# First layer of a graph network stack: features stored by partition, six adjacency stages, values in four parts

## The chip, the cores and the metric

The kernel runs on one core of a Trainium2 chip. The metric is the device time of one execution in microseconds (us). The core has a matrix engine (TensorE, in rows PE, its weight loads PEld), a vector engine (VectorE, DVE), a scalar engine (ScalarE, ACT), GpSimd (POOL), a sequencer that issues transfers (SyncE, SP), and 16 DMA engines that all queues share. ScalarE has a transfer queue of its own as well. PSUM, where TensorE writes, has 8 banks of 512 columns (float32).

## The reference

2048 tokens of 128 features go through four pairs of a graph layer and a feed-forward block, each added to x after a layer norm. The change is in the first graph layer alone:

```
x, adj            # (2048, 128) float32, (2048, 2048) int32 of 0 and 1
xn  = (x - mean) / sqrt(var + 1e-5)
x   = x + (adj @ (xn @ W.T)) / degree + b      # degree: row sums of adj
```

The rest (a Mamba2 block, three attention layers over the same adjacency, a gated, a top-k and a tropical feed-forward block) follows and reads x and the same mask.

## The kernel before

**Tiles.** T = 16 tiles of P = 128 tokens; NB = 4 blocks of TB = 4 tiles, 512 tokens each. x, xn are [128, 16, 128]. The transposed adjacency comes as 16 tiles of 128 x 2048 int32 (1 MB each) through a ring of four stages `stage_adj` in an arena that later layers reuse. VectorE casts each into the bf16 `mask` (`cast`, L1371), which all graph layers use.

**Loads.** SP issues x (L363, the DRAM rows in their own order, so that a partition gathers 16 pieces of 512 bytes), W0T and b0, then tiles 4 to 15 of the adjacency (L369), each as soon as `mask_ready` says that its stage was cast, then 49 loads of weights of all layers (L348). ScalarE's queue issues tiles 0 to 3 (L1066).

**Norm.** VectorE: `bn_stats` for 16 tiles (L1346), `bn_aggr` (L1354), a reciprocal root with ScalarE's Sqrt (L1070), then xn for 11 tiles (L1362), while ScalarE makes the other 5 (L1074). TensorE transposes 16 tiles (`norm_transposes`, L549) into banks 0 to 3, ScalarE copies the banks to XT (L1077).

**Values.** TensorE multiplies the 16 tiles with W0T into banks 4 to 7 (L567). To get float32 accuracy from bf16 matmuls, the value is written as a sum of three bf16 parts in XP0: ScalarE rounds it (L1081), VectorE subtracts that (L1376), ScalarE rounds the remainder (L1083), VectorE subtracts again (L1380) and sets the column of ones (L1381) that yields the degree. These run over all 2048 columns at a time. VectorE's order: norm, cast 0 to 3, L1376, cast 4 and 5, L1380, L1381, cast 6 to 8, the addition of b0 to x (L1386), cast 9 to 15.

**Gathering.** `gather(half, i, jt)` (L573) adds tile jt's share to the 128 output rows i in bank i, 385 columns. For the first 8 output tiles TensorE goes through jt as the mask comes in; all 8 banks are used, four of which held the values before. Then the second 8, bank by bank, 128 matmuls, while VectorE reads each bank out (L1393 to L1396).

Of the kernel before, what the change touches and what calls it, by code (L numbers as in the profile page):

```python
# [12 lines left out]
P = 128  # L13
# [24 lines left out]
def build(nc, ins, out):  # L38
    with ExitStack() as ctx:
# [77 lines left out]

        x_loaded = sem("x_loaded"); w_loaded = sem("w_loaded"); w0_loaded = sem("w0_loaded")
        adj_in = [sem(f"adj_in{i}") for i in range(4)]  # L120
        mask_ready = sem("mask_ready"); consts = sem("consts")
        var_ready = sem("var_ready"); sqrt_ready = sem("sqrt_ready")
        xn_ready = sem("xn_ready"); xn_act = sem("xn_act"); shift_ready = sem("shift_ready"); xnT_ps = sem("xnT_ps"); xnT_ready = sem("xnT_ready")
# [15 lines left out]
            return v.unsqueeze(len(v.shape)).broadcast_to(list(v.shape) + [n])  # L139

        stage_adj = lay(4, N, fresh=True).bitcast(I32)
        V0 = lay(T, D)
        XP0 = lay(T, 3 * D + 2, dt=BF16)
        R0 = lay(8, D)
# [214 lines left out]

        @block.sync
        def _(sp):
            sp.dma_start(x[:, :, :], ins["x"].rearrange("(t p) d -> p t d", p=P)).then_inc(x_loaded, 16)  # L363

            sp.dma_start(W["W0T"][:], ins["W0T"]).then_inc(w0_loaded, 16)
            sp.dma_start(W["b0"][:], ins["b0"].partition_broadcast(P)).then_inc(w0_loaded, 16)
            for jt in range(4, T):
                sp.wait_ge(mask_ready, jt - 3)
                sp.dma_start(stage_adj[:, jt % 4, :], ins["adjT"][jt * P:(jt + 1) * P, :]).then_inc(adj_in[jt % 4], 16)  # L369

            for name, src in small_loads:
                load(sp, W[name][:], ins[src])
            for name in row_loads:
                load(sp, W[name][:], ins[name].partition_broadcast(P))
            load(sp, W["vbias"][:, 0:D], ins["b3"].partition_broadcast(P))
            load(sp, W["WVu"][:, 0:D], ins["W3T"])
            load(sp, W["WVu3"][:, 0:D], ins["W3W"])
            sp.wait_ge(consts, 1)
            for h in range(2):
                load(sp, W["A1"][64 * h:64 * h + 64, h:h + 1], ins["a"][h, 0:64].unsqueeze(1))  # L380
                load(sp, W["A2"][64 * h:64 * h + 64, h:h + 1], ins["a"][h, 64:128].unsqueeze(1))
            assert len(ld) == N_W, (len(ld), N_W)

            sp.wait_ge(silu_done, 1)
            sp.dma_start(CT, conv_bc[DST:2 * DST, :]).then_inc(ct_in, 16)
            sp.wait_ge(x_ready, 2)
            sp.dma_start(w2e, ins["w2e"]).then_inc(w2e_loaded, 16)
            sp.wait_ge(xp3_ready, 1)
            for g in range(NG):
                for k in range(3):  # L390
                    sp.dma_start(xg[k:3 * (GF - 1) + k + 1:3, g, :], xp3[g * GF:(g + 1) * GF, k, :]).then_inc(xg_in if g else xg_first, 16)
            sp.wait_ge(xnT_ready, 9 * NB)
            sp.dma_start(dif_dram, dif_rows).then_inc(dif_out, 16)
            sp.wait_ge(dif_out, 16)
            for k in range(KP):
                if k >= RP:
                    sp.wait_ge(row_used, k - RP + 1)
                sp.dma_start(row_ring[k % RP], dif_dram[k, :].partition_broadcast(P)).then_inc(row_in[k % RP], 16)
            for first, last, units in ((0, T // 2, 2 * FT - 1), (T // 2, T // 2 + TB, 2 * FT), (T // 2 + TB, T, 2 * FT + 1)):
                sp.wait_ge(x_summed, units)  # L400
                sp.dma_start(out[first * P:last * P, :].rearrange("(t p) d -> p t d", p=P), x[:, first:last, :]).then_inc(out_done, 16)
            sp.wait_ge(out_done, 16 * 3)
# [136 lines left out]
        def _(pe):  # L539
            mm, tr = pe.matmul, pe.transpose  # L540

            def norm_transposes(q):

                for t in range(T):
                    if t % 3 < 2:
                        pe.wait_ge(xn_ready, XN_DVE[q] + t - t // 3 + 1)
                    else:
                        pe.wait_ge(xn_act, XN_ACT[q] + t // 3 + 1)
                    i = tr(ps[:, t // 4, (t % 4) * P:(t % 4 + 1) * P], xn[:, t, :], ident[:])  # L549
                    if t % 4 == 3:  # L550
                        i.then_inc(xnT_ps, 1)
# [8 lines left out]

            pe.wait_ge(consts, 3)
            norm_transposes(0)
            pe.wait_ge(w0_loaded, 32)
            for t in range(T):
                pe.wait_ge(xnT_ready, t // TB + 1)
                i = mm(ps[:, 4 + t // TB, t % TB * D:(t % TB + 1) * D], tok(t), W["W0T"][:], start=True, stop=True)  # L567
            i.then_inc(v0_ps, 1)
            pe.wait_ge(xp0_ready, 1)

            def gather(half, i, jt):

# [2 lines left out]
                if jt == T - 1:  # L575
                    m.then_inc(agg_ps, 1)

            for jt in range(T):
                pe.wait_ge(mask_ready, jt + 1)
                for i in range(8):  # L580
                    gather(0, i, jt)
# [476 lines left out]
        def _(act):  # L1058
# [3 lines left out]
                in_turn(act, "act", act_step, i)  # L1062

            for jt in range(4):
                act.dma_start(stage_adj[:, jt, :], ins["adjT"][jt * P:(jt + 1) * P, :]).then_inc(adj_in[jt], 16)  # L1066

            def norm(q):
# [6 lines left out]
                for b in range(NB):  # L1075
                    act.wait_ge(xnT_ps, NB * q + b + 1)
                    A(XT[:, b * BLK:(b + 1) * BLK], ps[:, b, :], ACT.Copy).then_inc(xnT_ready, 1)  # L1077
            norm(0)

            act.wait_ge(v0_ps, 1)  # L1080
            A(XP0[:, :, 0:D], v0_of_ps, ACT.Copy).then_inc(v0_rounded, 1)  # L1081
            act.wait_ge(v0_ready, 1)
            A(XP0[:, :, D:2 * D], V0, ACT.Copy).then_inc(v0_rounded, 1)  # L1083

            def mamba():
                norm(1)
# [240 lines left out]
        def _(dve):  # L1327
# [39 lines left out]

            def cast(jt):

                dve.wait_ge(adj_in[jt % 4], 16 * (jt // 4 + 1))  # L1370
                V.tensor_scalar(mask[:, jt, :], stage_adj[:, jt % 4, :], 1.0, None, ALU.is_equal).then_inc(mask_ready, 1)  # L1371
            for jt in range(4):
                cast(jt)

            dve.wait_ge(v0_rounded, 1)
            V.tensor_tensor(V0, v0_of_ps, XP0[:, :, 0:D], ALU.subtract).then_inc(v0_ready, 1)  # L1376
            cast(4)
            cast(5)
            dve.wait_ge(v0_rounded, 2)
            din(V.tensor_tensor(XP0[:, :, 2 * D:3 * D], V0, XP0[:, :, D:2 * D], ALU.subtract))  # L1380
            V.memset(XP0[:, :, 3 * D:3 * D + 2], 1.0).then_inc(xp0_ready, 1)  # L1381
            for jt in range(6, T):
                cast(jt)
                if jt == 8:
                    dve.wait_ge(w0_loaded, 32)
                    din(V.tensor_tensor(x[:, :, :], x[:, :, :], W["b0"][:].unsqueeze(1).broadcast_to([P, T, D]), ALU.add))  # L1386
            for t in range(T):
# [600 lines left out]
def layout(i):  # L1988

    def tiles(w):  # L1990
        return w.reshape(-1, P, w.shape[-1]).transpose(1, 0, 2)

    def cols(v):
        return v.reshape(-1, P).T
    win = i["L0_ffn_W_in"]
    order = np.concatenate([win[:, 0:DIN], win[:, 2 * DIN + 2 * DST:], win[:, DIN:2 * DIN + 2 * DST]], axis=1)
    return {
        "x": i["x"], "adjT": i["adj"].T,
        "W0T": i["L0_gnn_W"].T, "b0": i["L0_gnn_b"],
        "win": order, "convw": tiles(i["L0_ffn_conv_w"]), "convb": cols(i["L0_ffn_conv_b"]),  # L2000
        "dtb": i["L0_ffn_dt_bias"], "alog": i["L0_ffn_A_log"], "Dh": i["L0_ffn_D"], "nw": cols(i["L0_ffn_norm_w"]),
        "woutT": i["L0_ffn_W_out"].T, "wlin": i["L0_ffn_W_lin"], "blin": i["L0_ffn_b_lin"],
        "W1n": i["L1_gnn_W1"], "W2n": i["L1_gnn_W2"], "W3T": i["L1_gnn_W3"].T,
        "b12": np.stack([i["L1_gnn_b1"], i["L1_gnn_b2"]], axis=1), "b3": i["L1_gnn_b3"], "a": i["L1_gnn_a"],
        "wg": i["L1_ffn_Wg"], "bg": i["L1_ffn_bg"],
        "w1e": i["L1_ffn_W1"].transpose(1, 0, 2).reshape(D, E1 * H1), "b1c": cols(i["L1_ffn_b1"].reshape(-1)),
        "w2e": tiles(i["L1_ffn_W2"].reshape(E1 * H1, D)), "b2r": i["L1_ffn_b2"],
        "wqT": i["L2_gnn_Wq"].T, "wkT": i["L2_gnn_Wk"].T,

        "limit": (KSEL - (N - 1) + np.arange(N, dtype=np.float32)).reshape(T, P).T,  # L2010
        "wr": i["L2_ffn_wr"], "br": i["L2_ffn_br"], "w1m": i["L2_ffn_w1"], "b1m": cols(i["L2_ffn_b1"]),
        "w2m": tiles(i["L2_ffn_w2"]), "b2m": i["L2_ffn_b2"],
        "W3W": i["L3_gnn_W"], "W3WT": i["L3_gnn_W"].T, "a3": i["L3_gnn_a"].reshape(2, D).T,
        "Wt": tiles(i["L3_ffn_Wt"]), "bt": cols(i["L3_ffn_bt"]),
        "slx": tiles(i["L3_ffn_sl_cvx"]), "ofx": tiles(i["L3_ffn_of_cvx"]),
        "slc": tiles(i["L3_ffn_sl_ccv"]), "ofc": tiles(i["L3_ffn_of_ccv"]),
        "alpha": cols(i["L3_ffn_alpha"]), "Wc": i["L3_ffn_Wc"], "bc": cols(i["L3_ffn_bc"]),
        "Wg": i["L3_ffn_Wg"], "bgt": cols(i["L3_ffn_bg"]), "Wd": tiles(i["L3_ffn_Wd"]), "bd": i["L3_ffn_bd"],
    }
# [16 lines left out]
```

## Time and profile before

| | |
|---|---|
| time, median of 3 runs | 1562.51 us (1561.74 to 1563.91) |
| the profiled execution | 1561.92 us, its span 1560.1 us |
| PE / DVE / ACT / POOL busy | 80% / 81% / 66% / 42% of the span |
| HBM read | 76.47 MB |
| first layer's part (to the last x update, L1396) | 0 to 87.4 us |

Times in the trace are counted from the span's start. A wait is put down to what came last. In tables by stretch, PEclk is the clock granted to TensorE as a share of 2.4 GHz, and before its first record at 29 us it is shown as 1.00.

### The profile page before, as it was taken

To read this page: it belongs to the slowest core of one execution; us is meant where nothing else is said; L and a number is where in the kernel's file an instruction comes from. 1 tells how busy PE (TensorE), PEld (TensorE's weight loads), DVE (VectorE), ACT (ScalarE), POOL (GpSimd) and SP (SyncE) were. 2 spreads that over 40 slices of the span, in tenths; PEclk is the share of its full clock that TensorE was granted. 3 is DMA by queue.
4 is the path that set the end of the run, shared out by engine and by line. 5 is a ranking of instruction groups with operands and counts; after the bars stand their busy time and mean duration, and the time that the engine had idled before them with its cause. 6 is when DMAs were issued, how large, how long until landed. Compare 5 with 4: busy or idle time off the path is not lost.

```text
span 1560.1 us, 17984 instructions
## 1 busy us (share of the span) xinstructions
PE 1250.1 (80%) x6565; PEld 684.1 (44%) x6565; DVE 1258.2 (81%) x2307; ACT 1031.9 (66%) x1246; POOL 649.9 (42%) x235
## 2 busy tenths in 40 slices
PE   2998998888899979999899777778777799872343
PEld 2555556778677747776445411112111122211223
DVE  4765666889633385678888799999999999998998
ACT  2044335766333333443654699999999999999996
POOL 0000650000000000000000099999999999997675
PEclk9997999999899999999999899999999999995555
DMA  6800000000000000000000242222322222310000
GB/s 246 311 8 14 1 1 28 1 1 1 1 1 1 1 1 1 1 1 1 1 1 1 76 169 103 108 91 99 108 108 108 105 88 105 108 54 1 0 0 28
DMA packets 20176, 81.20 MB, mean 52 GB/s; under 512 B 5372, under 2 KB 9348, under 8 KB 11140
## 3 DMA queue, kind: packets, MB, share of 16 engines
q1 hardware_dynamic: 19510, 75.85, 13.6%
q10 hardware_dynamic: 576, 4.19, 0.7%
q8 instruction: 52, 0.85, 0.2%
q14 instruction: 38, 0.30, 0.1%
HBM read 76.47 MB, written 1.47 MB: 50 GB/s over the span
## 4 chain that ended last, share of the span: by engine, by line
PE 35%; DVE 31%; issue 18%; ACT 12%; DMA 2%; POOL 1%; ACTq 0%; DVEq 0%; POOLq 0%; SPq 0%
DVE mask L1927 15%; ACT ps L1320 7%; PE ps L752 6%; PE ps L794 4%; PE ps L873 4%; PE ps L775 4%; PE ps L864 3%; PE ps L667 2%; DVE xn L1570 1%; PE ps L573 1%; ACT xn L1182 1%; DVE XT L1574 1%; DMA arena<-in_adjT 1%; PE ps L950 1%; DVE stats L1346 1%
## 5 line engine op out<-in xcount | busy, mean ns | idle before, releaser
L1927 DVE SCALAR_TENSOR_TENSOR mask<-ps,w_Wt,mask 128x1024 f32<-128x1024 f32 x424 | 505.8, 1273 | 1.5 <-PE ps L950 1.5
L1286 ACT ACTIVATE ps<-ps,wstep 128x1024 f32<-128x1024 f32 x488 | 497.5, 1109 | 11.2 <-PE ps L950 8.1
L950 PE MATMUL ps<-arena,seld 96*128 96x512 bf16 x976 | 293.4, 386 | 78.1 <-ACT ps L1286 74.2
L493 POOL TENSOR_SCALAR arena<-arena,w_Wt 128x2048 f32<-128x2048 f32 x50 | 271.6, 5433 | 4.9
L466 POOL PARTITION_ALL_REDUCE arena<-arena x2 | 0.7, 372 | 518.6 <-DVE arena L1517 518.6
L752 PE MATMUL ps<-arena,xn 128*128 128x195 bf16 (+1 forms) x768 | 187.5, 278 | 29.3 <-DVE XT L1574 21.4
L950 PEld LDWEIGHTS ps<-arena,seld 96*128 96x128 bf16 x976 | 65.2, 98 | 279.2 <-ACT ps L1286 253.1
L950 PE MATMUL ps<-arena,selx 96*128 96x512 bf16 x544 | 164.8, 387 | 27.9 <-DVE mask L1927 25.2
L1182 ACT ACTIVATE xn<-arena 128x1024 bf16<-128x1024 f32 (+1 forms) x128 | 118.6, 933 | 60.4 <-PE ps L752 60.1
L752 PE MATMUL ps<-arena,XT 128*128 128x195 bf16 (+1 forms) x640 | 157.3, 286 | 0.0
L1967 DVE TENSOR_TENSOR arena<-arena,ps 128x1024 f32<-128x1024 f32 x112 | 128.2, 1216 | 7.1 <-ACT ps L1320 6.9
L1320 ACT ACTIVATE ps<-mask,offs,slope 128x1024 f32<-128x1024 f32 x112 | 127.9, 1194 | 3.9 <-DVE arena L1967 3.9
L487 POOL TENSOR_TENSOR arena<-arena,mask 128x2048 f32<-128x2048 f32 x25 | 113.1, 4525 | 3.7
L752 PEld LDWEIGHTS ps<-arena,xn 128*128 128x128 bf16 x768 | 76.8, 100 | 62.2 <-DVE XT L1574 30.1
L950 PEld LDWEIGHTS ps<-arena,selx 96*128 96x128 bf16 x544 | 40.9, 98 | 129.8 <-DVE mask L1927 99.0
L1219 ACT ACTIVATE arena<-ps,w_b1c 128x512 f32<-128x512 f32 x64 | 43.9, 687 | 75.8 <-PE ps L775 72.8
L1739 DVE SCALAR_TENSOR_TENSOR x<-ps,arena,x 128x128 f32<-128x128 f32 x128 | 36.0, 344 | 70.3 <-PE ps L794 70.3
L1570 DVE TENSOR_TENSOR xn<-xn,mask 128x1024 bf16<-128x1024 bf16 (+1 forms) x128 | 71.1, 555 | 24.9 <-ACT xn L1182 23.4
L1247 ACT ACTIVATE arena<-ps,arena 128x512 f32<-128x512 f32 x64 | 44.0, 688 | 62.8 <-PE ps L864 62.7
L873 PEld LDWEIGHTS ps<-arena 128*128 128x128 f32 x512 | 67.0, 191 | 30.7 <-issue 28.2
L1843 DVE TENSOR_TENSOR arena<-arena,mask 128x512 f32<-128x512 f32 x64 | 44.1, 692 | 39.5 <-ACT arena L1247 39.0
L1045 PE MATMUL ps<-w_Wd,mask 128*128 128x128 f32 x128 | 29.9, 425 | 52.7 <-POOL mask L524 46.1
(351 smaller groups left out, 2200.6 us busy)
## 6 DMA issues: line engine op xcount, KB each, us to landing
mask<-dif_dram SPq DMA_DIRECT2D x25, 1024.0 KB, 4.7
xn<-dif_dram SPq DMA_DIRECT2D x13, 1024.0 KB, 4.6
arena<-dif_dram SPq DMA_DIRECT2D x13, 1024.0 KB, 4.6
arena<-in_adjT SPq DMA_DIRECT2D x12, 1024.0 KB, 8.7
arena<-in_adjT ACTq DMA_DIRECT2D x4, 1024.0 KB, 9.4
arena<-arena SPq DMA_DIRECT2D x12, 128.0 KB, 2.5
w_w1e<-in_w1e SPq DMA_DIRECT2D x1, 1024.0 KB
arena<-in_w2e SPq DMA_DIRECT2D x1, 1024.0 KB, 4.9
```

What stands on the lines that cost most here:

```text
L487: i = pool.tensor_tensor(pool_max, pool_max, row, ALU.add)
L493: pool.tensor_scalar(pool_max, pool_max, W["Wt"][:, 3, D - KP + k + 1:D - KP + k + 2], None, ALU.max).then_inc(pool_step_d, 1)
L752: m = mm(ps[:, bank, col:col + 3 * w1], M, a["XP"][h][:, jt, s, :, :].rearrange("p k c -> p (k c)"), start=(jt == 0 and (s == 0 or a["bank ...
L775: mm(ps[:, n % 4, :], W["w1e"][:, (2 * e + k) * P:(2 * e + k + 1) * P], XT[:, b * BLK:(b + 1) * BLK], start=True, stop=True).then_inc(h1_p ...
L873: m = mm(ps[:, 2 + 2 * (b % 2) + i // 2, i % 2 * (D + 1):(i % 2 + 1) * (D + 1)], Er[:, n % RE, i * P:(i + 1) * P], xn1[:, jt, :], start=(j ...
L950: m = mm(ps[:, bank + b, :], sel.broadcast_to([3 * GF, P]), xg[:, g, c * BLK:(c + 1) * BLK], start=start, stop=True, skip_group_check=True)
L1182: A(a["M1"][n % RING], a["row"][h][:, g:g + span], ACT.Relu, bias=a["steep"][:, h, jt:jt + 1], scale=STEEP).then_inc(a["step_act"], 1)
L1286: A(state, state, ACT.Relu, bias=wstep[:, f, d + 1:d + 2]).then_inc(chain_act, 1)
L1320: A(ps[:, 2 * (n % 3):2 * (n % 3) + 2, :].rearrange("p b n -> p (b n)"), acc[:, f, cols], ACT.Identity, bias=offs[:, side, f, p:p + 1], sc ...
L1570: V.tensor_tensor(a["M1"][n % RING], a["M1"][n % RING], adjacent(n), ALU.min).then_inc(a["m1_ready"], 1)
L1927: V.scalar_tensor_tensor(dst, src, w, dst, ALU.add, ALU.max).then_inc(max_step, 1)
L1967: V.tensor_tensor(dst, dst, ps[:, 2 * (n % 3):2 * (n % 3) + 2, :].rearrange("p b n -> p (b n)"), op).then_inc(line_used, 1)
```

## The change

- The host stores x as `tiles(x)`: [128, 16, 128], as it lies in SBUF.
- The ring of adjacency stages has 6 places instead of 4; ScalarE's queue issues tiles 0 to 5, SP the rest.
- TensorE waits for W0T and b0 before the transposes, and takes the work of the values by blocks of four tiles, between the transposes of the next blocks.
- ScalarE's `norm(0)` is written out; the copies to XT (`tokens`), the first rounding (`high`) and the second (`middle`) run by blocks in a mixed order. On VectorE the two subtractions (`middle`, `low`) run by blocks between casts 0 to 5; the ones are set ahead of cast 0. `ROUNDED` holds the order of ScalarE's roundings.
- Gathering of tiles 0 to 3 goes to banks 0 to 3 first, then, once VectorE has read all values, to banks 4 to 7; from tile 4 on as before, each block of tiles with a wait for its part of XP0.
- b0 is added after cast 12 instead of cast 8.

```diff
-        stage_adj = lay(4, N, fresh=True).bitcast(I32)
+        stage_adj = lay(STAGES, N, fresh=True).bitcast(I32)
+        ROUNDED = {part: i + 1 for i, part in enumerate([(0, 0), (1, 0), (0, 1), (2, 0), (1, 1), (3, 0), (2, 1), (3, 1)])}
...
-            sp.dma_start(x[:, :, :], ins["x"].rearrange("(t p) d -> p t d", p=P)).then_inc(x_loaded, 16)
+            sp.dma_start(x[:, :, :], ins["x"]).then_inc(x_loaded, 16)
...
-            for jt in range(4, T):
-                sp.wait_ge(mask_ready, jt - 3)
-                sp.dma_start(stage_adj[:, jt % 4, :], ins["adjT"][jt * P:(jt + 1) * P, :]).then_inc(adj_in[jt % 4], 16)
+            for jt in range(STAGES, T):
+                sp.wait_ge(mask_ready, jt - STAGES + 1)
+                sp.dma_start(stage_adj[:, jt % STAGES, :], ins["adjT"][jt * P:(jt + 1) * P, :]).then_inc(adj_in[jt % STAGES], 16)
...
-            norm_transposes(0)
             pe.wait_ge(w0_loaded, 32)
-            for t in range(T):
-                pe.wait_ge(xnT_ready, t // TB + 1)
-                i = mm(ps[:, 4 + t // TB, t % TB * D:(t % TB + 1) * D], tok(t), W["W0T"][:], start=True, stop=True)
-            i.then_inc(v0_ps, 1)
-            pe.wait_ge(xp0_ready, 1)
+
+            def values(b):
+
+                pe.wait_ge(xnT_ready, b + 1)
+                for t in range(TB * b, TB * (b + 1)):
+                    i = mm(ps[:, 4 + b, t % TB * D:(t % TB + 1) * D], tok(t), W["W0T"][:], start=True, stop=True, skip_group_check=True)
+                i.then_inc(v0_ps, 1)
+            norm_transposes(0, range(0, 4))
+            norm_transposes(0, range(4, 8))
+            values(0)
+            norm_transposes(0, range(8, 12))
+            values(1)
+            norm_transposes(0, range(12, 16))
+            values(2)
+            values(3)
...
-            for jt in range(T):
+            pe.wait_ge(xp0_ready, 1)
+            for jt in range(TB):
+                pe.wait_ge(mask_ready, jt + 1)
+                for i in range(4):
+                    gather(0, i, jt)
+            pe.wait_ge(v0_ready, NB)
+            for jt in range(TB):
+                for i in range(4, 8):
+                    gather(0, i, jt)
+            for jt in range(TB, T):
+                pe.wait_ge(xp0_ready, jt // TB + 1)
                 pe.wait_ge(mask_ready, jt + 1)
...
+            def tokens(b):
+
+                act.wait_ge(xnT_ps, b + 1)
+                A(XT[:, b * BLK:(b + 1) * BLK], ps[:, b, :], ACT.Copy).then_inc(xnT_ready, 1)
+
+            def high(b):
+
+                act.wait_ge(v0_ps, b + 1)
+                A(XP0[:, TB * b:TB * (b + 1), 0:D], v0_of_ps[:, TB * b:TB * (b + 1), :], ACT.Copy).then_inc(v0_rounded, 1)
+
+            def middle(b):
+
+                act.wait_ge(v0_ready, b + 1)
+                A(XP0[:, TB * b:TB * (b + 1), D:2 * D], V0[:, TB * b:TB * (b + 1), :], ACT.Copy).then_inc(v0_rounded, 1)
+            tokens(0)
+            tokens(1)
+            high(0)
+            tokens(2)
+            high(1)
+            tokens(3)
+            middle(0)
+            high(2)
+            middle(1)
+            high(3)
+            middle(2)
+            middle(3)
...
+            def middle(b):
+
+                t = slice(TB * b, TB * (b + 1))
+                dve.wait_ge(v0_rounded, ROUNDED[b, 0])
+                V.tensor_tensor(V0[:, t, :], v0_of_ps[:, t, :], XP0[:, t, 0:D], ALU.subtract).then_inc(v0_ready, 1)
+
+            def low(b):
+
+                t = slice(TB * b, TB * (b + 1))
+                dve.wait_ge(v0_rounded, ROUNDED[b, 1])
+                V.tensor_tensor(XP0[:, t, 2 * D:3 * D], V0[:, t, :], XP0[:, t, D:2 * D], ALU.subtract).then_inc(xp0_ready, 1)
+            din(V.memset(XP0[:, :, 3 * D:3 * D + 2], 1.0))
+            cast(0)
+            cast(1)
+            middle(0)
+            cast(2)
+            middle(1)
+            low(0)
+            cast(3)
+            middle(2)
+            low(1)
+            middle(3)
+            low(2)
+            cast(4)
+            low(3)
+            for jt in range(5, T):
                 cast(jt)
...
-                if jt == 8:
+                if jt == 12:
...
-        "x": i["x"], "adjT": i["adj"].T,
+        "x": tiles(i["x"]), "adjT": i["adj"].T,
```

## Rows read from the trace of the kernel before

**Rows 1.** Chain of waits, 0 to 100 us: start, us, engine or DMA, tile, line.
```profile
0.85 15.99 DMA x<-in_x
...
53.17 8.74 DMA arena<-in_adjT
61.94 1.24 DVE mask L1371
...
64.86 21.31 PE ps L573 x128
```

**Rows 2.** Table by stretch: busy us of each engine (instructions), PEclk, DMA share, GB/s.
```profile
0.00:5.00 5.00, 0.00 (x0) 0.00 (x0) 0.00 (x0) 1.28 (x1) 3.12 (x18) 1.00 0.63 211
3.00:16.00 13.00, 0.00 (x0) 0.00 (x0) 0.00 (x0) 1.22 (x1) 1.50 (x7) 1.00 1.01 388
16.00:28.00 12.00, 4.47 (x21) 4.49 (x22) 10.61 (x52) 4.41 (x10) 0.00 (x0) 1.00 0.04 9
30.00:45.00 15.00, 6.08 (x29) 3.50 (x28) 10.13 (x9) 3.79 (x2) 0.00 (x0) 0.68 0.97 383
35.00:40.00 5.00, 0.00 (x0) 0.00 (x0) 5.00 (x4) 1.91 (x1) 0.00 (x0) 0.55 0.94 370
45.00:60.00 15.00, 15.00 (x91) 8.85 (x90) 9.62 (x8) 0.00 (x0) 0.00 (x0) 0.98 1.01 417
```

**Rows 3.** Timeline of the transfers' issues: start, us, queue, line, out<-in.
```profile
0.79 2.12 ACTq L1066 DMA_DIRECT2D arena<-in_adjT  x4
0.85 0.89 SPq L363 DMA_DIRECT2D x<-in_x  x1
...
27.11 26.39 SPq L369 DMA_DIRECT2D arena<-in_adjT  x12
...
77.21 2.46 SPq L348 DMA_DIRECT2D w_A<-in_a  x4
```

**Rows 4.** Transfers: issue to landing (L1066, then x), w_w2m; queues from 6 to 10 us.
```profile
DMA to landing us min/median/max: 4.9/9.4/14.0
...
x<-in_x SPq DMA_DIRECT2D x1, 0.5 KB, 16.0
...
w_w2m<-in_w2m SPq DMA_DIRECT2D x1, 256.0 KB
...
q10 hardware_dynamic: 171, 1.27, 82.1%
q1 hardware_dynamic: 170, 0.35, 23.3%
```

**Rows 5.** Timeline of VectorE, ScalarE, TensorE; last two: groups by form (busy, mean ns).
```profile
23.04 2.90 DVE L1362 TENSOR_SCALAR xn<-x,mv,lnv 128x128 f32<-128x128 f32 x11
23.16 2.03 ACT L1074 ACTIVATE xn<-x,lnv 128x128 f32<-128x128 f32 x5 [1.45 <-DVE lnv L1359]
25.86 4.63 DVE L1371 TENSOR_SCALAR mask<-arena 128x2048 bf16<-128x2048 int32 x4
26.97 4.54 PE L567 MATMUL ps<-w_W0T,XT 128*128 128x128 f32 x32
37.93 2.28 DVE L1380 TENSOR_TENSOR arena<-arena 128x2048 bf16<-128x2048 f32 x1
L1077 ACT ACTIVATE XT<-ps 128x512 f32<-128x512 f32 x4 | 2.3, 588 | 0.5 <-PE ps L549 0.5
L1843 DVE TENSOR_TENSOR arena<-arena,mask 128x512 f32<-128x512 f32 x64 | 44.1, 692 | 39.5 <-ACT arena L1247 39.0
```

**Rows 6.** TensorE by stretch: busy us (instructions), PEclk, DMA share, GB/s.
```profile
35.00:46.00 11.00, 5.57 (x19) 0.53 0.97 378
46.00:63.00 17.00, 16.80 (x103) 1.00 1.02 409
...
274.00:278.00 4.00, 1.68 (x17) 0.98 0.00 0
278.00:281.00 3.00, 2.29 (x15) 0.50 0.00 0
```

More of the change, by code:

```diff
@@ L119, in build @@
         x_loaded = sem("x_loaded"); w_loaded = sem("w_loaded"); w0_loaded = sem("w0_loaded")
-        adj_in = [sem(f"adj_in{i}") for i in range(4)]
+        STAGES = 6
+        adj_in = [sem(f"adj_in{i}") for i in range(STAGES)]
         mask_ready = sem("mask_ready"); consts = sem("consts")
@@ L540, in _, with norm_transposes @@
             mm, tr = pe.matmul, pe.transpose
-            def norm_transposes(q):
-                for t in range(T):
+            def norm_transposes(q, tiles=range(T)):
+                for t in tiles:
                     if t % 3 < 2:
@@ L562, in _ @@
             pe.wait_ge(consts, 3)
-            norm_transposes(0)
             pe.wait_ge(w0_loaded, 32)
-            for t in range(T):
-                pe.wait_ge(xnT_ready, t // TB + 1)
-                i = mm(ps[:, 4 + t // TB, t % TB * D:(t % TB + 1) * D], tok(t), W["W0T"][:], start=True, stop=True)
-            i.then_inc(v0_ps, 1)
-            pe.wait_ge(xp0_ready, 1)
+            def values(b):
[11 more added lines that the diff above has]
+            values(3)
             def gather(half, i, jt):
@@ L1062, in ain @@
                 in_turn(act, "act", act_step, i)
-            for jt in range(4):
+            for jt in range(STAGES):
                 act.dma_start(stage_adj[:, jt, :], ins["adjT"][jt * P:(jt + 1) * P, :]).then_inc(adj_in[jt], 16)
@@ L1077, in norm @@
                     A(XT[:, b * BLK:(b + 1) * BLK], ps[:, b, :], ACT.Copy).then_inc(xnT_ready, 1)
[L1078 to L1083, printed above, removed]
+            act.wait_ge(var_ready, ROOTS[0])
+            A(lnv[:, 1, :], lnv[:, 0, :], ACT.Sqrt).then_inc(sqrt_ready, 1)
+            act.wait_ge(shift_ready, ROOTS[0])
+            for t in range(2, T, 3):
+                A(xn[:, t, :], x[:, t, :], ACT.Identity, bias=lnv[:, 3, t:t + 1], scale=lnv[:, 2, t:t + 1]).then_inc(xn_act, 1)
+            def tokens(b):
[19 more added lines that the diff above has]
+            middle(3)
             def mamba():
@@ L1368, in cast @@
             def cast(jt):
-                dve.wait_ge(adj_in[jt % 4], 16 * (jt // 4 + 1))
-                V.tensor_scalar(mask[:, jt, :], stage_adj[:, jt % 4, :], 1.0, None, ALU.is_equal).then_inc(mask_ready, 1)
-            for jt in range(4):
-                cast(jt)
[L1375 to L1383, printed above, removed]
-                if jt == 8:
+                dve.wait_ge(adj_in[jt % STAGES], 16 * (jt // STAGES + 1))
+                V.tensor_scalar(mask[:, jt, :], stage_adj[:, jt % STAGES, :], 1.0, None, ALU.is_equal).then_inc(mask_ready, 1)
+            def middle(b):
[21 more added lines that the diff above has]
+            for jt in range(5, T):
+                cast(jt)
+                if jt == 12:
                     dve.wait_ge(w0_loaded, 32)
```

## The prediction

> **What bounds the kernel now.** I read the chain of waits over the first 100 us first. The span begins with 15.99 us of waiting for the features x, and later has two long pieces of "DMA arena<-in_adjT" (the second, 8.74 us, stands), each ended by one cast of 1.24 us (L1371) [rows 1]. The last of these casts is that of the last adjacency tile, and it ends at 61.94 + 1.24 = 63.18 us. After it come 8 short matmuls, and the second half of the aggregation, 128 matmuls from 64.86 us that wait for nothing outside TensorE and VectorE. So the question for this change is one time: when is tile 15 of the adjacency cast? All later work hangs on it and isn't touched by the diff.
>
> Second, DMA by stretches [rows 2]. It moves 388 GB/s from 3 to 16 us, 9 GB/s from 16 to 28 us, then 383 and 417 GB/s up to 60 us. The idle stretch is the prize: all four stages are full, and the first one is only given back when VectorE has cast it, which it does after the whole norm. The issue rows say the same: SP issues tile 4 at 27.11 us [rows 3]. Through the stage 16 tiles, x, and two 64 KB loads must come in: 17 x 1.049 + 0.13 = 17.96 MB.
>
> Third, why x is so late. ScalarE's queue issues its four tiles at 0.79 us, SP issues x at 0.85 us [rows 3], but x lands 16.0 us after its issue, at 16.85 us; the four tiles land 4.9 to 14.0 us after theirs [rows 4]. From 6 to 10 us both queues put through the same number of packets, 171 and 170, but 1.27 MB on ScalarE's and 0.35 MB on SP's [rows 4]: x goes in 2 KB packets against 8 KB ones, turn by turn. It is listed with 0.5 KB an element row, while w_w2m, which is stored as it lies in SBUF like the new x, stands with its full 256 KB [rows 4].
>
> **Part 1, x as it lies in SBUF.** One 8 KB run per partition, as for a tile of the adjacency. Taking turns with tile 0 at equal packets, x lands when both are in. Tile 0 landed at 0.79 + 4.9 = 5.7 us almost alone; another 1.05 MB at the mean rate of [rows 2], (388 + 383 + 417)/3 = 396 GB/s, is 2.65 us. So x lands at 8.35 us instead of 16.85, 8.5 us sooner. The bounds are 5.7 us (x wholly first) and 16.9 us (nothing gained, rival 3). I take the middle value because the packet counts of [rows 4] were equal. The norm moves along: first normalized tile at 23.04 - 8.5 = 14.5, last at 25.94 - 8.5 = 17.4 us [rows 5].
>
> The Trainium skill, "DMA: Bandwidth & Descriptors", section on queues, rings and completion order, says each DMA engine takes turns between queues packet by packet; the 171 and 170 packets agree. Nothing above needs it.
>
> **Part 2, six stages.** ScalarE's queue issues six tiles, at 0.53 us each (2.12 for four [rows 3]), done at about 4 us, before its first real work. Those six, x and the small loads are 7.4 MB; 0 to 5 us moved 1.06 MB [rows 2], so the stream begins at 5 - 1.06/0.396 = 2.4 us, and it is busy until 2.4 + 18.8 = 21.2 us. Tile 6 may be issued when tile 0 is cast: 17.4 + 0.1 for the memset + 1.16 (4.63/4 [rows 5]) = 18.7 us, and moves about 1.1 us later (SP issued at 27.11, and DMA was idle to 28), 19.8 us. That is 1.4 us before the queue runs dry. Later tile j needs cast j-6 about 1.1 us before tile j-1 is in: cast 2 by 25, cast 3 by 27.5, cast 4 by 30, one per 2.65 us. W0T and b0 lie right behind x on SP's queue, so the wait for them, now ahead of the transposes, costs nothing if they are in by 14.5; before, they landed with x.
>
> **Part 3, values in quarters between the casts.** Before, 16 products (4.54 us from 26.97), a rounding, a subtraction, a second rounding and a second subtraction over 2048 columns ran one after another, with two casts between; the last, 2.28 us on VectorE, began at 37.93 [rows 5], and only at 40.3 us could gathering start. Now each is a quarter: 0.69 us on VectorE (L1843, the same 512 columns), 0.59 us on ScalarE (L1077) [rows 5]. Worked through by each engine's order: ScalarE's five norm tiles end at 16.7 us (2.03 us); its first two token blocks at 17.8. TensorE computes block 0 of the values by 19.0 (8 of the 32 instructions: 1.14 us at the mean of 4.54, 2.3 at twice that if the clock is low; I take 1.7, as TensorE has just begun), blocks 1 to 3 at about 21.3, 22.6, 24. VectorE: cast 0 18.7, cast 1 19.9, middle 0 20.6, cast 2 21.8, middle 1 22.6, low 0 23.6 (ScalarE's middle 0 stands behind tokens 3), cast 3 24.8, middle 2, low 1, middle 3, low 2 to 27.2, cast 4 28.4, low 3 29.1, cast 5 30.3. Every one of these is ahead of the times of part 2, so VectorE never starves DMA. VectorE's whole work from 17.4 us is 16 x 1.2 + 8 x 0.69 + 2.28 for b0 (2048 columns, as L1380) + 0.1 = 27.1 us, with some 1.2 us of waits 45.7 us. VectorE is thus close behind DMA, and not the bound. Splitting costs 8 x 0.69 - 2 x 2.28 = 0.96 us there, hidden behind DMA; uncovered it would be 1 us.
>
> What is queued behind the new waits: a VectorE piece that waits for ScalarE holds the next cast, and through it the issue on SP. That cover is 1.4 us at tile 6 and 2 to 3 us at tiles 8 and 9. The move of the b0 addition (2.28 us) from tile 8 to tile 12 holds casts 13 (43.6 to 44.8 us); tiles 14 and 15 land at 45.2 and 47.8, so it is caught up.
>
> **The sum.** DMA runs without a gap: 2.4 + 17.96 MB/0.396 = 47.8 us for tile 15, cast 1.24 us, 49.0 us. Before it was 63.18 us: 14.2 us saved. TensorE starts gathering at about 24 us, not 40.4. 8 matmuls are 8 x 0.166 = 1.33 us (21.31/128 [rows 1]) against 2.65 us of a tile, so it has caught up by tile 11 and adds after the last cast only what it adds now. The second half starts at 64.86 - 14.2 = 50.7 us, and everything behind it moves by the same. The weights of L348 were issued from 53.5 (27.11 + 26.39) to 79.67 us (77.21 + 2.46) [rows 3] for a use at about 87.4 us; now they are issued once tile 15 is (cast 9, about 35 us), so to 61, for a use at 73: covered, with more room than before. Span 1560.1 - 14.2 = 1545.9; the profiled execution was 1561.92, 1.8 more, so 1547.7; it lay 0.6 under the median of 1562.51: **1548.3, told as 1548 us**.
>
> Bounds of the sum: at 417 GB/s [rows 2] tile 15 is in at 45.5, VectorE is level, cast 46.8: 16.4 us saved, 1546. At 370 GB/s, the slowest 5 us stretch (35 to 40) [rows 2], it is in at 50.9: 11 us saved, 1551.5.
>
> **Rivals.**
> 1. *The stream is slower.* 370 GB/s throughout, or VectorE held up by the values until DMA has gaps of 3 us in all: 1551.5. For it: 383 GB/s from 30 to 45 us. Against: 409 to 417 afterwards with the same tiles. The Trainium skill, "DMA: Bandwidth & Descriptors", Specifications, has an HBM limit per core of some 358 GB/s; by it the stream would take 50.2 us and the kernel 1553. The rows of 388 to 417 GB/s speak against it as a cap.
> 2. *TensorE's clock falls while it waits for tiles.* Before, it had a backlog, busy 16.80 of 17 us from 46 to 63 at full clock [rows 6]. Afterwards it is busy 1.33 of 2.65 us. Where it was busy 1.68 of 4 us (274 to 278), the next stretch was granted 0.50, which is 1.2 GHz [rows 6]; from 35 to 46 us it shows 0.53 after being idle. At 1.2 GHz a matmul costs 0.16 us more (twice 0.166): the last tile's 8 and about 16 of the second half, 24 x 0.16 = 3.8 us at most, 1552; half that is likelier, 1550. The Trainium skill, "TensorE: Matmul & The Clock Gate", Part 1 on the clock gate, says that activity releases the throttle and idling brings it back; the rows agree.
> 3. *x comes no sooner*, because its transfer is still cut into small pieces. Then the norm ends at 25.9 as now, tile 6 moves from 28.2, ten tiles take 10.49/0.396 = 26.5 us, cast at 55.9: 7.2 us saved by the stages alone, 1555. Against: the w_w2m row. Worse still, if ScalarE's six tiles went first, x would land at 21, the cast of tile 15 end near 60, and the time be within 0.2% of before.
> 4. *Slower than before:* the clock never rises in the whole layer because gathering now comes in short pieces. The 128 matmuls of the second half at 1.2 GHz would cost 128 x 0.16 = 20.4 us, the last tile 1.3, against 14.2 saved: 1570. It decides from 14.2/0.16 = 89 slow matmuls. Against: before, from a cold start at 40.4, full clock was back by 46 [rows 6]; 128 in a row should do the same.
>
> **How the numbers follow.** Forecast 60%; slower stream 12%; clock 15%; x no sooner 7%; x behind all tiles 3%; slower 3%. The range takes in the forecast's bounds and rivals 1 and 2 added up in part, 1545 to 1555, and leaves out the rest. A measurement of this kernel can tell about 0.2% (3 us) from no change. Faster 94%, same 3%, slower 3%.
>
> **What would show it.** In the profile after: x lands at 8 to 9 us; no stretch between 3 and 47 us under 350 GB/s; the last cast (was L1371) ends at 49 us; first gather near 24 us; the 128 matmuls start at 50.7 and take 21.3 us; the granted clock is 1.00 from 40 us on. Wrong would be: a low-rate stretch near 20 us (tile 6 late), casts waiting for ScalarE after 25 us (part 3), or a first normalized tile after 17 us (part 1).

## The result, and the profile after

The changed kernel took 1542.41 us, median of 4 runs (1541.96 to 1544.37), against 1562.99 us of the kernel before (4 runs, 1561.74 to 1563.91). The ratio is 0.9871, with a 95% interval of 0.9854 to 0.9888. It is faster, as forecast, but by 20.6 us and not by 14.9, and it lies below the range of 1545 to 1555. The profiled execution had a span of 1540.2 us.

Where did the time come from? First the chain of waits of the changed kernel over the first 100 us; it answers to [rows 1].

```profile
0.80 7.52 DMA x<-in_x
8.34 3.21 DVE stats L1393 x16
...
28.16 4.55 DVE mask L1418 x4
32.73 13.32 DMA arena<-in_adjT
46.08 1.24 DVE mask L1418
47.45 2.88 PE ps L584 x9
...
51.62 21.31 PE ps L584 x128
```

x lands at 8.3 us (16.85 before), and the 128 matmuls of the second half start at 51.62 us (64.86 before): 13.24 us sooner. The span is 19.9 us shorter. So 6.7 us of the first comparison lie behind the only layer that was changed. One line of the kernel before belongs beside this. It shows how close TensorE stood behind DMA there: the 8 matmuls of tile 15 began after TensorE had been idle for only 0.42 us, in work that it had started at 40.43 us.

```profile
63.22 1.48 PE L573 MATMUL ps<-arena,mask 128*128 128x385 bf16 x8 [0.42 <-DVE mask L1371]
```

The table by stretch answers to [rows 2] and [rows 6] (busy us of PE, PEld, DVE, ACT, POOL, then PEclk, DMA share, GB/s).

```profile
5.00:10.00 5.00, 0.00 (x0) 0.00 (x0) 1.66 (x9) 0.29 (x1) 0.00 (x0) 1.00 1.02 427
10.00:15.00 5.00, 0.00 (x0) 0.02 (x1) 4.48 (x33) 0.58 (x2) 0.00 (x0) 1.00 0.86 320
15.00:20.00 5.00, 4.74 (x25) 4.33 (x26) 4.96 (x14) 3.40 (x9) 0.00 (x0) 1.00 1.01 424
20.00:25.00 5.00, 4.91 (x38) 3.89 (x37) 5.00 (x7) 3.76 (x8) 0.00 (x0) 1.00 1.02 426
...
35.00:40.00 5.00, 3.63 (x22) 1.81 (x20) 2.45 (x2) 0.00 (x0) 0.00 (x0) 1.00 1.01 421
40.00:45.00 5.00, 2.29 (x14) 1.00 (x11) 4.49 (x3) 0.00 (x0) 0.00 (x0) 1.00 1.01 415
45.00:50.00 5.00, 4.37 (x17) 1.84 (x18) 2.62 (x3) 0.00 (x0) 0.00 (x0) 0.66 1.04 388
```

The idle stretch of 16 to 28 us is gone: DMA moves 424 and 426 GB/s from 15 to 25 us. But there is a dip where none was expected, 320 GB/s from 10 to 15 us. And TensorE, busy only 2.29 of 5 us from 40 to 45, is granted 0.66 on average from 45 to 50.

The timeline of VectorE, SP and TensorE shows the order of the values (start, us) and answers to [rows 5].

```profile
17.49 2.36 DVE L1418 TENSOR_SCALAR mask<-arena 128x2048 bf16<-128x2048 int32 x2
18.75 15.82 SPq L371 DMA_DIRECT2D arena<-in_adjT  x10
19.86 0.69 DVE L1423 TENSOR_TENSOR arena<-ps,arena 128x512 f32<-128x512 f32 x1
...
22.95 13.57 PE L584 MATMUL ps<-arena,mask 128*128 128x385 bf16 x80
...
27.48 0.68 DVE L1429 TENSOR_TENSOR arena<-arena 128x512 bf16<-128x512 f32 x1
28.08 4.62 DVE L1418 TENSOR_SCALAR mask<-arena 128x2048 bf16<-128x2048 int32 x4
...
48.62 1.23 DVE L1418 TENSOR_SCALAR mask<-arena 128x2048 bf16<-128x2048 int32 x1 [1.31 <-DMA arena<-in_adjT]
```

Gathering starts at 22.95 us, tile 6 is issued at 18.75, and tile 15 is cast at 48.62 + 1.23 = 49.85 us, behind DMA. In this profile no value piece has a wait ahead of it; in other profiles of the same kernel the longest such wait was 0.63 us.

Most of the gain behind the layer is in the Mamba block, in code that is the same in both. The loop that transposes and multiplies there (L628 before, L649 after; duration of one in ns, minimum, median, maximum), in the kernel before and then the changed one:

```profile
L628 PE MATMUL ps<-w_win,XT x32: 379/634/793, 124.7 to 152.0; 128*128 128x256 f32 x32
```
```profile
L649 PE MATMUL ps<-w_win,XT x32: 379/483/793, 111.1 to 132.7; 128*128 128x256 f32 x32
```

The loop ran for 27.3 us before and for 21.6 after, which is 5.7 of the 6.7 us. Its matmuls took 379 to 793 ns, and before more of them were long. The granted clock goes with it, before and then after:

```profile
134.00:152.00 18.00, 18.00 (x52) 11.03 (x51) 4.96 (x11) 4.26 (x12) 0.00 (x0) 0.53 0.00 1
```
```profile
120.00:138.00 18.00, 16.44 (x75) 10.61 (x73) 9.29 (x17) 6.99 (x18) 1.77 (x2) 0.91 0.00 0
```

Before, TensorE stood at 1.2 GHz (0.53 on average) through the last 18 us of the loop. After, a stretch that holds all but the first 9 us of the loop has 0.91. Is that the change's doing?

### The profile page after: what moved, and what is told of

It is laid out like the page before. It is cut to its first block, busy times and chain, and to the rows that moved or that the text cites. A ratio compares the mean times of both kernels' runs of the same rounds, so it can differ in the third digit from the quotient of the medians.

```text
span 1540.2 us, 17989 instructions
## 1 busy us (share of the span) xinstructions
PE 1240.2 (81%) x6547; PEld 677.9 (44%) x6565; DVE 1258.1 (82%) x2313; ACT 1032.4 (67%) x1252; POOL 649.9 (42%) x235
## 4 chain that ended last, share of the span: by engine, by line
PE 34%; DVE 32%; issue 18%; ACT 13%; DMA 1%; POOL 1%; ACTq 0%; DVEq 0%; POOLq 0%
DVE mask L1989 15%; ACT ps L1367 7%; PE ps L773 6%; PE ps L815 4%; PE ps L894 4%; PE ps L796 4%; PE ps L885 3%; PE ps L584 2%; ACT xn L1229 2%; DVE xn L1632 1%; PE ps L688 1%; DVE XT L1636 1%; DVE stats L1393 1%; PE ps L971 1%; DVE arena L1472 1%
## 5 line engine op out<-in xcount | busy, mean ns | idle before, releaser
L1066 PE MATMUL ps<-w_Wd,mask 128*128 128x128 f32 x128 | 30.3, 429 | 52.7 <-POOL mask L526 46.1
```

## Experiments: the 6.7 us behind the layer

**Theory 1**: these microseconds are the clock of TensorE, which falls and rises at moments that differ from one execution to the next; the first comparison caught the two kernels at different ends. **Theory 2**: the change leaves something behind that speeds up the later layers.

**More fillers.** These are matmuls whose result nobody reads. They stand near the start of the loop, ahead of its first transposes. Both kernels, with

```diff
-                            keep_busy(7, 14)
+                            keep_busy(7, 20)
```

> The kernel before, with 20 instead of 14 filler matmuls ahead of the transposes of the Mamba block (L637), so that TensorE does not sit idle for the 1.54 us that it waits for ScalarE's last silu. Theory 1 (the 6.3 us that the change gained outside its own layer are TensorE's clock: the loop of L637 and L628 stood at 1.2 GHz for 17.1 us before and for 3.4 us after): the clock stays up or comes back at once and the time falls by 5 to 7 us, to about 1556.5. Theory 2 (these 6.3 us come from something that the change left behind, as weights that land earlier, and the clock only follows): no change, within 1 us of 1563.

> The changed kernel with 20 instead of 14 filler matmuls at the same place. Theory 1: only the one low window of 3.4 us is left to gain, two or three steps of the loop at 0.82 us more: 1.5 to 2.5 us faster than the changed kernel, about 1540.5. Theory 2: within 1 us of 1542.4. If the fillers delay the transposes: up to 0.5 us slower.

**A shift of 1.65 us.** Both kernels, with this ahead of the cast itself in `cast`:

```diff
+                for k in range(8 if jt == T - 1 else 0):
+                    din(V.tensor_scalar(R0[:, 0, 0:16], lnv[:, 2, :], 1.0, None, ALU.mult))
```

> The kernel before with 8 small VectorE instructions of 0.205 us each (1.65 us) ahead of the cast of tile 15, which only shifts everything behind it. Theory 1, if the state of the clock in the Mamba loop hangs on where its decisions fall in the loop: the time does not move by 1.65 us but by 1.65 minus up to 6 (1559 to 1560.5 if the loop recovers early, 1564.6 if not). Theory 2: exactly 1.6 to 1.7 us slower, 1564.6, with the loop at low clock as before.

> The changed kernel with the same 1.65 us ahead of the cast of tile 15. Theory 1: either 1544.1 (loop recovers as it does) or up to 6 us more, 1550 (loop stays at 1.2 GHz as in the kernel before). Theory 2: 1544.1.

These four ran on one chip, beside 20 executions of the kernel before, whose median was 1559.56 us with a range of 1555.71 to 1566.17. That range is the first finding: the three runs on which the prediction rested lay within 2.2 us, and the same program spreads over 10.5 us.

| kernel | median us (runs) | ratio to before, 95% interval |
|---|---|---|
| before_warm | 1555.97 (10) | 0.9975, 0.9957 to 0.9992 |
| after_warm | 1541.51 (4) | 0.9882, 0.9851 to 0.9912 |
| before_d8 | 1559.22 (10) | 0.9996, 0.9977 to 1.0015 |
| after_d8 | 1546.57 (5) | 0.9915, 0.9885 to 0.9945 |

The fillers alone make the kernel before 3.6 us faster, less than the 5 to 7 that theory 1 gave, but clear of no change, which theory 2 gave. So the low clock in this loop costs time in the kernel before, without the change. The shift of 1.65 us has no cost that can be measured in the kernel before, but 1.65 us would be a ratio of 1.0011, inside the interval: its median decides nothing between the theories. Its profile does. The second half started at 67.03 us, later than the 64.86 of [rows 1], and the span was 1554.2 us, 5.9 us shorter. So a kernel without the change can have the short time behind the layer. after_warm and after_d8, with 4 and 5 runs in this spread, can't tell 1.5 us; their middles agree with the expected 1540.5 and 1544.1 to within 2.5.

The unchanged kernels were run again, for more samples.

> The kernel before, as it is, for another look at what lies behind the first layer. Theory 1 (the clock's decisions fall differently in each execution): the first layer ends at 87.4 us as in the first profile, within 0.7 us; what follows takes 1466 to 1474 us, and differs from the first profile's 1473.5 only where the granted clock differs. Theory 2: both alike.

> The changed kernel as it is, run often. Theory 1 (the first comparison held 13.3 us of the change and some 6 to 7 us of where the clock's steps happened to fall in later layers): many runs of both spread over 6 to 10 us each, and the middle of the changed kernel lies 13 to 15 us under that of before, at about 1545 to 1546. Theory 2 (the 6.9 us belong to the change): 20 us apart, as in the first comparison.

> The kernel before, often. If its spread is the clock's (1555.7 to 1566.2 so far): median 1558 to 1560, range of some 8 us, and ratio 1.00 against itself within 0.002. Rival: it has a tight mode of its own at 1562.5, as in the first three executions; then the median comes back to 1562.

> The changed kernel, often. If only the 13.2 us of the layer are its own: median 1545 to 1546. If the layers behind gain 2 to 3 us on average as well: 1542 to 1543, as in the two comparisons so far (1542.4 and 1542.6).

before_again: one run of 1560.21 us, its second half from 63.90 us, 1 us sooner than in the first profile. after_again: 1542.64 us (6 runs) against 1558.43 (11), ratio 0.9898 (0.9879 to 0.9916), so 15.8 us and not 20.6; theory 1 had 13 to 15, with a median of 1545 to 1546. before_more: 1559.64 us (12 runs, 1555.90 to 1565.69), ratio 0.9989 (0.9971 to 1.0008) to the same program, as expected from a spread of its own. after_more: 1547.98 us (6 runs, 1539.63 to 1548.20), ratio 0.9906 (0.9878 to 0.9933), 14.7 us; its median lies above both forecasts, by 2 us and more.

after_more is the direct counterpart of the first profile: the same program as the changed kernel, and its profiled execution took 1546.2 us instead of 1540.2. Its chain and its loop, and then the loop of before_more:

```profile
51.53 21.31 PE ps L584 x128
```
```profile
L649 PE MATMUL ps<-w_win,XT x32: 379/631/793, 113.5 to 138.1; 128*128 128x256 f32 x32
```
```profile
L628 PE MATMUL ps<-w_win,XT x32: 379/483/793, 126.7 to 148.3; 128*128 128x256 f32 x32
```

The layer ends as in the changed kernel (51.53 against 51.62), the loop takes 24.6 us and not 21.6, and the span is 6.0 us longer. The kernel before, in before_more, has the short loop of the changed one (21.6 us). Here is what lies between the start of the second half and the end of the span ("rest"), which is the same code in all of them. The last column adds up how long the trace's clock records show 1.2 GHz in the rest.

| execution | second half from | span | rest | loop, us | at 1.2 GHz, us |
|---|---|---|---|---|---|
| before | 64.86 | 1560.1 | 1495.2 | 27.3 | 221 |
| before_again | 63.90 | 1558.5 | 1494.6 | 23.0 | 221 |
| before_more | 64.81 | 1559.1 | 1494.3 | 21.6 | 214 |
| before_d8 | 67.03 | 1554.2 | 1487.2 | 23.0 | 207 |
| after | 51.62 | 1540.2 | 1488.6 | 21.6 | 207 |
| after_again | 51.84 | 1539.0 | 1487.2 | 23.0 | 207 |
| after_d8 | 53.19 | 1540.3 | 1487.1 | 21.5 | 200 |
| after_more | 51.53 | 1546.2 | 1494.7 | 24.6 | 217 |

A long rest (1494 to 1495) and a short one (1487 to 1489) occur with and without the change, and the long ones are those with more time at 1.2 GHz. The two are not fixed levels: x_six and x_split below have 1491.8 and 1491.7. Over the 13 profiles without more fillers the correlation of the rest with the time at 1.2 GHz is 0.88. The three profiles of the kernel before as it is all have the long rest. For the short one without any edit there are only whole spans: in the 66 executions they go down to 1553.7 us, which, less the 63.9 to 65.5 us at which the second half starts, leaves a rest of 1488 to 1490 (an estimate). It isn't always the loop that is hit. Of after_more's 6.0 us, 2.5 lie ahead of the loop and 3.0 in it. In before_again the median of the loop's matmuls was 488 ns, and TensorE stood at the low clock ahead of it, from 92 to 106 us (table by stretch of before_again):

```profile
92.00:106.00 14.00, 14.00 (x50) 10.88 (x50) 1.31 (x6) 5.10 (x10) 0.00 (x0) 0.51 0.01 1
```

Theory 1 holds for single executions, and the first comparison's 6.7 us are of that size. That the clock causes the differences is shown for the loop by the fillers; for the rest as a whole it is a correlation. What theory 1 leaves open is the mean. Over all executions measured, the kernel before averaged 1560.3 us (66, standard deviation 3.2) and the changed one 1543.9 us (16, 3.0): 16.4 us apart, with a standard error of 0.8 (root of 3.2 squared / 66 + 3.0 squared / 16). That is 3.2 us more than the layer's 13.2. The first comparison's eight executions are 20.1 us apart in the mean, so 3.7 us of that is what these eight happened to catch. Executions of one comparison resemble each other (four of after_more's six lie at 1547.97 to 1548.20), so this error is too small, and whether the rest gains some 3 us on average or nothing isn't settled.

## Experiments: which part of the change makes the 13.2 us

Here the start of the second half is read from one profile each. It does not hang on what comes behind it. Four profiles with the first layer of the kernel before (before, before_again, before_more, before_warm) have it at 63.90 to 65.48 us, and four with that of the changed kernel (after, after_again, after_more, after_warm) at 51.53 to 51.84.

**x alone**: the kernel before with the DMA of x and the host layout of the change.

> The kernel before with the new layout of x alone: four stages, values undivided. x lands at 8.3 us, the norm ends at 17.4, but DMA has only four tiles to move and runs dry at about 16 us; tile 4 is issued at 18.7. Twelve tiles at 2.5 to 2.8 us each put tile 15 at 51 to 53 us and the second half at 54 to 56, 9 to 11 us sooner than before (64.86). Rival: most of the gain needs the stages, then less than 5 us.

**Six stages alone**: the kernel before with `STAGES = 6` in the ring, SP's and ScalarE's loops.

> The kernel before with six stages alone: x lands as late as now (16.9 us), the six tiles are in at 21, tile 6 moves at 28: the second half starts 7 us sooner than before, at 58. Rival: x is pushed back behind the six tiles (21 us) and only 2 to 3 us are left.

**x and six stages**: the kernel before with both of these edits. **Divided values alone**: the changed kernel with four stages and the old x. **x with divided values**: the changed kernel with four stages. The last two have

```diff
-        STAGES = 6
+        STAGES = 4
```

> The change without the division of the values: x as it lies, six stages, the values in whole pieces between casts 3 and 6 as before. Tile 15 should be cast at 50 us as in the change, if VectorE's order is not the bound. Theory A (the division was needed because TensorE became the bound: in six_only it still had a backlog at the last cast and the second half began 5.8 us behind it): gathering starts at 31.8 us, 17 matmuls at low clock and 111 at full one take 24 us, and the second half starts at 56 to 57 us against 51.6, so 8 us sooner than before. Rival (DMA is the bound with or without it): second half at 51.6 to 52.5.

> The kernel before with the division of the values and the new order alone (x in small pieces, four stages). x lands at 16.9 us, DMA runs dry at 16 and starts again at 28 as before. Theory A: gathering starts at 31.5 instead of 40.4 us, TensorE has no backlog, but DMA sets the end: tile 15 cast at 60 to 62, second half at 62 to 63.5, 1.5 to 3 us sooner than before. Rival: nothing gained, 64.9, as before, if DMA's pace alone had set it already.

> The change with four stages instead of six. DMA runs dry at 16 us and tile 4 moves at 20: 4 us of DMA lost against six stages. Second half at 53.5 to 55.5 us (x_only: 56.0), that is 2 to 4 us behind the change. Rival: the ring of four also starves DMA between 20 and 30 us, while VectorE is at the values; then 56 or later.

| x as it lies | six stages | values divided | gathering from, us | last cast ends | second half from | sooner than before |
|---|---|---|---|---|---|---|
| | | | 40.43 | 63.18 | 64.86 | |
| | yes | | 42.72 | 60.55 | 66.70 | -1.8 |
| | | yes | 32.41 | 62.64 | 64.59 | 0.3 |
| yes | | | 32.15 | 54.33 | 56.05 | 8.8 |
| yes | | yes | 23.60 | 54.25 | 56.28 | 8.6 |
| yes | yes | | 31.26 | 49.79 | 54.70 | 10.2 |
| yes | yes | yes | 22.95 | 49.85 | 51.62 | 13.2 |

x alone is worth 8.8 us, close to the 8.5 us by which it lands sooner: the last cast and the start of gathering both move by as much. With x in place the stages give 1.4 us and the division nothing, but both together 4.4. The 1.4, like the 0.3 of the division alone, is no more than the four profiles of before differ by; the other steps are clear of that.

The two columns of times say why. The second half has to wait for two things: the last cast, and TensorE's gathering, which takes about 23 us from its start when it is never kept waiting and the values are undivided. x moves both. The stages bring the last cast from 54.33 to 49.79 us, but not TensorE: x_six casts tile 15 as early as the change, and its second half starts 4.91 us behind that cast, because TensorE is busy. Its chain of waits:

```profile
31.26 22.15 PE ps L574 x121
53.44 0.16 DVE deg L1394
...
54.70 21.31 PE ps L574 x128
```

The division in turn brings gathering forward by some 8 us and leaves the last cast where it is (54.33 and 54.25 us, 49.79 and 49.85). Without the stages the cast is the bound, and nothing is gained. The forecasts of split_only (62 to 63.5 us) and x_split (53.5 to 55.5) missed for that reason, and their rivals (nothing gained; 56 or later) came true.

The profile of six_only shows the same (timeline of VectorE's work, then TensorE's gathering):

```profile
18.89 3.19 DVE L1347 BATCH_NORM_STATS2 stats<-x 128x6 f32<-128x128 f32 x16 [18.89 <-DMA x<-in_x]
...
59.32 1.23 DVE L1372 TENSOR_SCALAR mask<-arena 128x2048 bf16<-128x2048 int32 x1 [1.31 <-DMA arena<-in_adjT]
...
65.44 0.16 DVE L1394 COPY deg<-ps 128x1 f32<-128x1 f32 x1 [4.89 <-PE ps L574]
```
```profile
42.72 23.82 PE L574 MATMUL ps<-arena,mask 128*128 128x385 bf16 x128 [8.92 <-DVE arena L1382]
```

Two things happen. The two further tiles on ScalarE's queue take turns with x, which now lands at 18.9 us, 2 us later. And the last cast ends at 60.55, 2.6 us sooner, but TensorE began to gather only at 42.72 and had 128 matmuls in one unbroken piece of 23.82 us before it: VectorE waits 4.89 us for it. TensorE had become the bound. I had expected 58 us for six_only, 7 us sooner: wrong, because rival 3 of the prediction was worked out by DMA alone, with a last cast at 55.9 us. Even that cast came 4.6 us later: x landed 2 us later, and DMA moved only 326 GB/s from 30 to 35 us and 356 from 40 to 45. For x_six the same reasoning, now with TensorE in it, gave 56 to 57; it measured 54.70.

## Experiments: the dip, and what it hid

From 11 to 14 us DMA moves 272 GB/s in the changed kernel. SP's queue is then at b0, which one row of DRAM feeds to all 128 partitions. W0T ahead of it has the same number and size of packets and no dip. So b0 was stored 128 times, with the 20 fillers from above:

```diff
-            sp.dma_start(W["b0"][:], ins["b0"].partition_broadcast(P)).then_inc(w0_loaded, 16)
+            sp.dma_start(W["b0"][:], ins["b0"]).then_inc(w0_loaded, 16)
...
-        "W0T": i["L0_gnn_W"].T, "b0": i["L0_gnn_b"],
+        "W0T": i["L0_gnn_W"].T, "b0": np.tile(i["L0_gnn_b"], (P, 1)),
```

> The changed kernel with 20 filler matmuls instead of 14 in the Mamba block, and with b0 stored 128 times in DRAM so that its load reads 128 rows and not one row 128 times. The fillers gain 1 to 4 us in the middle of many runs. The stretch of 11 to 14 us, in which DMA moved 235 to 294 GB/s beside b0's packets, should come back to 380 or more if the repeated reading of one row is the cause, and tile 15 land 0.8 to 1 us sooner; if small packets as such are the cause, nothing changes there.

The table by stretch, the changed kernel first, then best:

```profile
11.00:14.00 3.00, 0.00 (x0) 0.00 (x0) 2.55 (x24) 0.22 (x1) 0.00 (x0) 1.00 0.79 272
```
```profile
11.00:14.00 3.00, 0.00 (x0) 0.00 (x0) 2.58 (x24) 0.21 (x1) 0.00 (x0) 1.00 1.01 413
...
30.00:35.00 5.00, 5.00 (x32) 2.97 (x31) 4.78 (x5) 0.00 (x0) 0.00 (x0) 1.00 0.92 326
```

The dip is gone: the repeated row was the cause, not the size of the packets. It wasn't chance either. The seven other profiles with x as it lies and the repeated row have 263 to 283 GB/s in this stretch (among them x_only, x_six and x_split), and best2 has 410. But the last cast ends at 50.14 us, no sooner than the 49.85 of the change. The microsecond comes back as a gap from 30 to 35 us, 326 GB/s, while VectorE is busy 4.78 of 5 us: DMA waits for stages to be given back. In this version VectorE's order is level with DMA. Casts 4, 5 and 6 were therefore put between the last value pieces:

```diff
             cast(3)
             middle(2)
+            cast(4)
             low(1)
             middle(3)
+            cast(5)
             low(2)
-            cast(4)
+            cast(6)
             low(3)
-            for jt in range(5, T):
+            for jt in range(7, T):
```

> Fillers and the stored b0 as in best, and casts 4, 5 and 6 moved ahead of VectorE's last value pieces. If VectorE's order held DMA up in best (326 GB/s from 30 to 35 us), tile 15 is cast 1 us sooner than in best (50.1), at about 49, and the second half starts at 50.8; median 1538.5. Rival: gathering of tiles 0 to 3 into banks 4 to 7 starts 1 us later and TensorE sets the end: second half at 52.

```profile
48.02 1.24 DVE mask L1418
51.02 21.31 PE ps L584 x128
```

The last cast ends at 49.26 us (49 forecast). The second half starts 0.9 us sooner than in best (51.92) and 0.6 sooner than in the change, outside the 51.53 to 51.84 of the latter's profiles: the claim holds, for a gain of less than a microsecond. Of the versions tried these two are the fastest: best 1539.58 us (4 runs), ratio 0.9876 (0.9858 to 0.9894), beside after_again's 1542.64; best2 1538.87 us (6 runs), 0.9869 (0.9845 to 0.9893), beside after_more's 1547.98. They can't be told from each other.

## Why the prediction was right or wrong

- **What bounds the kernel** held in part: the cast of tile 15 set the layer's end before and after. But TensorE stood right behind it, with 0.42 us of idle time ahead of tile 15's matmuls. The cast came 13.3 us sooner, and with TensorE's work left as it was (x_six) only 10.2 us of that reached the second half.
- **Part 1** held: x landed at 8.32 us (8.35 forecast), the norm ended at 17.4, and x_only gives 8.8 us for an x that is 8.5 sooner.
- **Part 2** held: tile 6 was issued at 18.75 us (18.7), no gap at 20 us. One term was mis-sized: 17.96 MB at 396 GB/s. Tile 15 was cast at 49.85 us, not 49.0, and that it came so close is partly luck, as errors of both signs meet. Away from the dip the stream ran at 415 to 427 GB/s up to 45 us, more than I took. Against that, b0's load cost a microsecond, and the bytes were too few: by 48.6 us DMA had moved 18.77 MB and not 17.96. From 46 to 48.57 us only 39 of 833 packets had 8 KB or more. Most of the others can only be of the weights that stand behind tile 15 on SP's queue, and they moved before the last of tile 15 was in. "No stretch under 350 GB/s" was wrong at the dip (320). The HBM limit of some 358 GB/s in the Trainium skill, "DMA: Bandwidth & Descriptors", Specifications, was no cap for this stream: 424 and 426 GB/s are measured, with one core at work.
- **Part 3** held, with gathering from 22.95 us (24 forecast). What I did not see is that the division is the condition for the stages (3.1 us, x_six against the change): I counted its cost on VectorE against DMA, and never asked where TensorE would stand without it.
- **The sum** had 14.2 us for the layer, and it was 13.2.
- **Rival 2** was right in that the clock fell before the second half (0.66 from 45 to 50 us), and wrong in its price, which was nothing. The slow matmuls were the last of tile 13 and those of tile 14, and VectorE still began to read 0.51 us after the last cast. The second half started 1.77 us behind that cast, and so it did in after_again, whose granted clock was 1.00 all the way from 5 to 60 us.
- **The step that failed** is "everything behind it moves by the same", and with it the range. The sum put the change of the rest at nothing; it was 6.7 us, from 1495.2 to 1488.6. I read it from one profile, and took three runs within 2.2 us for the kernel's spread, which is 10.8 us in 66 executions. The layers behind took 1487 to 1496 us in single executions of unchanged code. I used the clock as a rival only inside the layer, and only as a loss. The row of 274 to 278 us in [rows 6], a fall of the clock far behind the change, was in my hands. The median of 1542.41 was 20.6 us under its partner; over all executions on record the means are 16.4 us apart. A range that allowed the rest to move by 8 us either way would have held this median and that of after_more, 1547.98. Why the rest is shorter by some 3 us in the mean, or whether it is, stays open.

## What to carry to other kernels

When a transfer stream bounds a stage, make the first transfer that compute needs as coarse as the ones beside it: here the queues took turns packet by packet, and x in small packets landed 8.5 us later. Deepening a ring pays only if no engine behind it is left with a backlog: work out, for every consumer, when it would end if it were never kept waiting, and not just the producer's gaps. And if TensorE's clock goes up and down in layers that a change does not touch, compare the touched stage by its own milestones, and give the total a range as wide as many runs of the old kernel.

## What the runs showed of the hardware that was not expected

- Loading one DRAM row of 512 bytes to 128 partitions slowed the whole DMA stream, from 413 to 272 GB/s for 3 us; 128 different rows of the same size did not (best against the change).
- Packets of 512 bytes (W0T) in turns with 8 KB ones cost nothing visible: 418 GB/s from 8 to 10 us.
- One program's granted clock differs from execution to execution, and its time with it. The same loop of the Mamba block took 21.6 us in one execution of the changed kernel and 24.6 in another, and 21.6 to 27.3 in three of the kernel before. With 20 filler matmuls and not 14 near its start it took 19.6 to 20.1 us in all four profiles, and the kernel before became 3.6 us faster. (six_only and split_only had 20.0 us with 14.)
